# Four slot tiles by one-hot products instead of three; the sums added by halves of the tokens, the products' part last

## What was changed

`LATE` goes from three to four: tile 43 is no longer sent, and its mask lies in the room of `dnB_raw`. `down_e` of tile 45 now waits for the low part of tile 43, which shares its bank, and two low parts stand ahead of the last `keep_actT` instead of one. The third array is read back in halves instead of quarters. All three arrays are added by halves of the tokens, each half waiting only for the same half of the array ahead of it, and the four banks' parts are added behind them; each store follows its bank's part.

```diff
--- before.py
+++ after.py
@@ -43,7 +43,7 @@
 SLOT_TILES = (TOK * TOPK + EXP * (P - 1)) // P
 SLOTS = SLOT_TILES * P
 ROW = D + 2 * TOPK + 1
-PIPE0, RING, SUMS, LATE = 2, 4, 3, 3
+PIPE0, RING, SUMS, LATE = 2, 4, 3, 4
 SENT = SLOT_TILES - LATE
 
 BACK = ((0, 2), (2, 4), (4, 6), (6, 8))
@@ -282,7 +282,7 @@
                    for j, at in enumerate((h_at["sdn_h"][0], h_at["rows"][0], zone_a))]
         assert after("sums_in0") <= h_at["dnB"][0] and after("sums_in1") <= after("rows")
         hits = [sb(f"hits{j}", [P, TOK], F32R, at=at)
-                for j, at in enumerate((h_at["dnB_hi0"][0], h_at["lgx"][0], h_at["lgx"][0] + 4 * TOK))]
+                for j, at in enumerate((h_at["dnB_hi0"][0], h_at["lgx"][0], h_at["lgx"][0] + 4 * TOK, h_at["dnB_raw"][0]))]
         assert after("hits2") <= h_at["who_f"][0] and after("hits0") <= zone_b
         y_h = sb("y_h", [P, LATE, D], F32R, at=after("sums_in2"))
         y_l = sb("y_l", [P, LATE, D], F32R, at=after("y_h"))
@@ -308,7 +308,7 @@
         filled = sem("filled")
         dve_step = sem("dve_step")
         gathered = [sem(f"gathered{i}") for i in range(TILES)]
-        last_sum_loaded, sum_loaded = [*ld_x, ld_norm, ld_up], [ld_const, ld_gate]
+        last_sum_loaded, sum_loaded = ld_x, [ld_const, ld_gate]
         last_tile = [SENT - SUMS + a for a in range(SUMS)]
         sum_zeroed, dest_ready = sem("sum_zeroed"), sem("dest_ready")
         wbd_ready, hid_ready, ssq_ready, msq_ready = map(sem, ("wbd_ready", "hid_ready", "ssq_ready", "msq_ready"))
@@ -343,7 +343,7 @@
         r_sent = [sem(f"r_sent{i}") for i in range(RING)]
         r_in, r_hi, r_lo, r_gu, r_sil, r_act, r_ta, r_act_hi, r_actT, r_dn, r_wd, r_y = map(
             sem, ("r_in", "r_hi", "r_lo", "r_gu", "r_sil", "r_act", "r_ta", "r_act_hi", "r_actT", "r_dn", "r_wd", "r_y"))
-        out_ready, stored = sem("out_ready"), sem("stored")
+        back_added, out_ready, stored = sem("back_added"), sem("out_ready"), sem("stored")
 
         def ring_count(s):
 
@@ -520,8 +520,8 @@
                     sp.dma_start(sums_in[j][:], back).then_inc(sum_loaded[j], 16)
                 else:
                     sp.wait_ge(r_gu, SLOT_TILES)
-                    for g, (t0, t1) in enumerate(BACK):
-                        sp.dma_start(sums_in[j][:, t0:t1], back[:, t0:t1]).then_inc(last_sum_loaded[g], 16)
+                    for h in range(2):
+                        sp.dma_start(sums_in[j][:, 4 * h:4 * h + 4], back[:, 4 * h:4 * h + 4]).then_inc(last_sum_loaded[h], 16)
             ot = t["out"].rearrange("(t p) d -> p t d", p=P)
             for g, (i, j) in enumerate(BACK):
                 sp.wait_ge(out_ready, g + 1)
@@ -1314,22 +1314,28 @@
                     keep_actT(s - 1)
                 pick_row(s)
             late_low(SENT)
+            late_low(SENT + 1)
             keep_actT(SLOT_TILES - 1)
-            late_low(SENT + 1)
             late_low(SENT + 2)
+            late_low(SENT + 3)
 
             def tokens(sums, i, j):
                 return sums[:, i:j].rearrange("p t d -> p (t d)")
 
-            for j in range(SUMS - 1):
-                dve.wait_ge(sum_loaded[j], 32)
-                link(V.tensor_tensor(tokens(res, 0, TILES), tokens(sums_in[j], 0, TILES), tokens(res, 0, TILES), ALU.add))
+            for j in range(SUMS):
+                for h in range(2):
+                    if j == SUMS - 1:
+                        dve.wait_ge(last_sum_loaded[h], 32)
+                    elif h == 0:
+                        dve.wait_ge(sum_loaded[j], 32)
+                    if j:
+                        dve.wait_ge(back_added, 2 * j - 1 + h)
+                    r4 = tokens(res, 4 * h, 4 * h + 4)
+                    V.tensor_tensor(r4, tokens(sums_in[j], 4 * h, 4 * h + 4), r4, ALU.add).then_inc(back_added, 1)
             for g, (t0, t1) in enumerate(BACK):
                 dve.wait_ge(r_dn, SLOT_TILES + g + 1)
-                link(V.tensor_tensor(tokens(res, t0, t1), bank[g][:, :], tokens(res, t0, t1), ALU.add))
-                dve.wait_ge(last_sum_loaded[g], 32)
-                V.tensor_tensor(tokens(res, t0, t1), tokens(sums_in[SUMS - 1], t0, t1), tokens(res, t0, t1),
-                                ALU.add).then_inc(out_ready, 1)
+                dve.wait_ge(back_added, 2 * SUMS - 1 + g // 2)
+                V.tensor_tensor(tokens(res, t0, t1), bank[g][:, :], tokens(res, t0, t1), ALU.add).then_inc(out_ready, 1)
 
 
         @block.tensor
```

## The computation

```python
h = hidden_states.reshape(-1, 256)                     # 1024 tokens
probs = softmax(h @ router_w.T)
top_vals, top_idx = top_k(probs, 4)
top_vals = top_vals / maximum(top_vals.sum(-1, keepdims=True), 1e-09)
comb = zeros((1024, 16)).at[arange(1024)[:, None], top_idx].add(top_vals)
g = einsum('nh,ehi->eni', h, w_gate)                   # 16 experts, 176 inner features
u = einsum('nh,ehi->eni', h, w_up)
y = einsum('eni,eih->enh', silu(g) * u, w_down)
routed = einsum('enh,ne->nh', y, comb)
...
return x + routed + sg * shared                        # x: the residual
```

## Baseline

| what | us |
|---|---|
| median of three runs (lowest, highest) | 334.24 (333.41, 334.87) |
| the profiled execution: its own time, its span | 336.96, 335.2 |
| TensorE, VectorE, ScalarE, GpSimd busy in the span | 297.5, 225.6, 182.3, 158.1 |
| mask of one late tile on VectorE; copy of the token numbers of a sent tile | 0.84; 0.15 |
| low part `y_l` of a late tile on VectorE | 0.48 |
| VectorE idle ahead of the first sum, until 322.10 | 3.42 |
| store of a quarter of the result, from issue to landing | 2.1 |

### Profiler output for the unedited kernel

How to read it: one execution, slowest core, us unless ns; L and a number is a source line. 1 busy time by engine, 2 the same in 40 slices (tenths; PEclk the granted TensorE clock), 3 DMA queues, 4 the chain that set the end, 5 groups by cost and what they waited for, 6 DMA issues and landing times.

```text
span 335.2 us, 7453 instructions
## 1 busy us (share of the span) xinstructions
PE 297.5 (89%) x2553; PEld 259.1 (77%) x2553; DVE 225.6 (67%) x615; ACT 182.3 (54%) x400; POOL 158.1 (47%) x124
## 2 busy tenths in 40 slices
PE   0899898999999999898799997699998999998950
PEld 0368686776889989796588897499998899998850
DVE  3487898852464476776865888766676566666856
ACT  1356746854555537475555555356665566665500
POOL 3700164751000354500377776737776677776500
PEclk9999999999999999999999999899999999999995
DMA  5384000009999918940144339238887878887793
GB/s 151 107 280 145 2 2 5 2 2 274 288 236 383 396 67 158 349 170 2 64 129 146 119 113 334 67 73 134 131 130 106 133 120 132 130 131 123 120 309 137
DMA packets 46751, 49.42 MB, mean 147 GB/s; under 512 B 4908, under 2 KB 45036, under 8 KB 46716
## 3 DMA queue, kind: packets, MB, share of 16 engines
q1 hardware_dynamic: 38588, 38.70, 39.1%
q0 software_dynamic: 8128, 10.25, 20.1%
HBM read 27.86 MB, written 21.07 MB: 146 GB/s over the span
## 4 chain that ended last, share of the span: by engine, by line
PE 49%; DVE 14%; DMA 13%; POOL 9%; issue 9%; ACT 4%; POOLq 0%; SPq 0%; ACTq 0%; DVEq 0%
PE bank L1345 19%; PE quad L1345 18%; POOL slots_d L604 8%; DMA slot_rows<-slots_d 6%; PE quad L1665 3%; DMA sums_in<-sum_d 3%; DVE g_sb L1100 2%; DMA slots_d<-rows,slot 2%; DVE dnA_l L1301 1%; PE quad L1421 1%; DMA sum_d<-y,dest 1%; DMA wgath<-in_cond_w,cond_rows 1%; PE bank L1701 1%; PE bank L1702 1%; PE bank L1689 1%
## 5 line engine op out<-in xcount | busy, mean ns | idle before, releaser
L620 POOL DMA_INDIRECT sum_d<-y,dest x44 | 68.7, 1562 | 30.8 <-issue 12.7
L604 POOL DMA_INDIRECT slots_d<-rows,slot x32 | 34.5, 1079 | 12.7 <-issue 9.4
L1345 PE MATMUL quad<-e_gu_h,e_in_h 128*128 x94 | 35.0, 372 | 0.7 <-DVE e_in_l L1266 0.7
L1345 PE MATMUL quad<-e_gu_h,e_in_l 128*128 x94 | 30.9, 329 | 0.0
L1345 PE MATMUL quad<-e_gu_l,e_in_h 128*128 x94 | 30.8, 328 | 0.0
L889 ACT ACTIVATE sil<-quad 128x176 f32<-128x176 f32 x47 | 14.9, 318 | 27.0 <-PE quad L1345 27.0
L1266 DVE TENSOR_TENSOR e_in_l<-quad,e_in_h 128x256 fp32r<-128x256 f32 x47 | 19.9, 423 | 13.0 <-ACT e_in_h L885 13.0
L1272 DVE TENSOR_TENSOR act<-sil,quad 128x128 f32<-128x128 f32 x47 | 13.5, 288 | 20.9 <-ACT sil L889 20.7
L548 POOL TENSOR_TENSOR ex<-ex,rtotal 128x512 f32<-128x512 f32 x8 | 10.2, 1273 | 34.9 <-DVE rtotal L1041 34.9
L897 ACT ACTIVATE y<-bank,wd 128x256 f32<-128x256 f32 x44 | 20.9, 475 | 7.8 <-PE bank L1702 7.8
L1665 PE MATMUL quad<-consts,slot_rows 128*128 128x128 f32 x94 | 19.0, 283 | 4.5 <-DMA slot_rows<-slots_d 4.4
(11 more groups left out here) (330 smaller groups left out, 1012.9 us busy)
## 6 DMA issues: line engine op xcount, KB each, us to landing
slot_rows<-slots_d SPq DMA_DIRECT2D x47, 132.5 KB
e_gu<-in_e_gu SPq DMA_DIRECT2D x8, 704.0 KB, 9.7
slots_d<-fill SPq DMA_DIRECT2D x5, 1060.0 KB, 11.7
sum_d<-fill SPq DMA_DIRECT2D x3, 1152.0 KB, 14.9
dnA<-in_e_dn SPq DMA_DIRECT2D x2, 1024.0 KB, 8.2
sums_in<-sum_d SPq DMA_DIRECT2D x2, 1024.0 KB, 8.4
sgu<-in_s_gu SPq DMA_DIRECT2D x10, 128.0 KB, 3.7
res<-in_x SPq DMA_DIRECT2D x2, 512.0 KB, 3.9
```

The costliest lines, as they stand in the source:

```text
L604: pool.indirect_dma_start(slots_d, bass.IndirectOffsetOnAxis(slot[:, i * TOPK + k:i * TOPK + k + 1], 0), rows[:, i, :], None, bounds_check ...
L620: pool.indirect_dma_start(sum_d[s % SUMS], bass.IndirectOffsetOnAxis(dest[:, s:s + 1], 0), y[:, s % RING, :], None, bounds_check=TOK + P - ...
L1345: ins = MM(out, a_, b_, start=start and j == 0, stop=stop and j == len(parts) - 1, **kw)
```

## Forecast, written ahead of the run

The tail was taken as bound by the way through DRAM and VectorE behind it, not TensorE. Earlier landing 2.07, additions 0.5, stores -0.3 made about 2.3 us less: 332.0 us, range 330.6 to 333.7.

## Timing with the edit

The kernel now needs 0.53% less time.

The changed kernel takes 332.35 us against 334.52 for the kernel before (medians of 18 runs each); the ratio is 0.9947 with a 95% interval of 0.9924 to 0.997. By these ratios the change is worth some 1.8 to 2.4 us. Every ratio here compares fast runs alone, taken side by side in one batch, so it need not be the quotient of the two medians beside it.

What follows compares the result with a forecast made beforehand.

Steps and rivals of the forecast that it cites:

- The main cause: Tail, way through DRAM: with tile 43 out, the chain that ends the kernel hangs on the tile before, 2.07 us earlier.
- the 16 more products: TensorE in the tail: even at a full 0.27 us each they end by 327.7, when the banks are first wanted.
- the landing moves with the start: Read-backs of the arrays: each should start and land about 2.07 us earlier, the second array at 322.85.
- The term of the additions: VectorE's last work: pieces no longer wait for the one just ahead, about 7.2 us, half a microsecond less.
- The stores: End of the tail: the last store comes perhaps 0.3 us later because the four stores come closer together.
- The feared case: Third array's read-back: if its halves still land near 327.3, the end is about 0.5 us ahead of before, at 333.7.

## Review

### Why the prediction was right, and where its mechanism was too simple

**The outcome.** Forecast was 332.0 us, 2.3 less than before, with a range of 330.6 to 333.7; measured was 332.35, 2.2 less by the medians, and 1.8 less by the ratio of 0.9947 (interval 1.0 to 2.5).

**The main cause.** Taking tile 43 off the way through DRAM makes most of the gain, by the times: with the fourth late tile alone, and the additions as before, the kernel took 331.94 us against 334.04 (ratio 0.9940). With the new order of the additions alone it took 333.38 against 334.04 (0.9988); the intervals of the two, 0.9903 to 0.9976 and 0.9957 to 1.002, overlap a little. What VectorE's last work waits for is the landing of the second array of sums. Counted from ScalarE's weighing of tile 44, a point that both kernels share, it moved from 10.18 us (9.35 with the new order alone) to 7.43 and 7.60 in two profiles of the changed kernel, and 7.95 with the fourth tile alone. The whole tail, from that weighing to the end of the span, was 20.46 us before, 17.25 and 17.37 with the whole change, but 19.14 with the fourth tile alone and 19.19 with the new order alone: in the profiled execution of the fourth tile alone, the slowest of its twelve, part of the earlier landing was lost again to a wait for TensorE (0.95 us, see the 16 more products below), and there the tail does not set the two halves of the change apart.

**The step that was too simple: the landing moves with the start.** The prediction took the time from issue to landing as fixed, so that a start 2.07 us earlier would be a landing 2.07 earlier. The start did move by 2.12 us (from 0.71 to 2.83 ahead of the weighing of tile 44). But the traces say that start and traffic (one send fewer on the DMA engines) both count, and that each moves the landing by something like a microsecond. The four combinations, one profile to a number, as the landing of the second array behind that weighing:

| | 44 sends | 43 sends |
|---|---|---|
| read-backs start as before | 10.18 and 9.35 us | 8.39 us |
| read-backs start a tile earlier | 8.35 us | 7.43, 7.60 and 7.95 us |

Along a row, one send fewer is worth 0.4 to 0.9 us with the early start and 1.0 to 1.8 with the late one; down a column, the earlier start is worth 0.4 to 1.0 with 43 sends and 1.0 to 1.8 with 44. Together they make 1.4 to 2.8, which happens to lie around the 2.07 that was forecast from the start alone: that this term came out right is partly luck. The upper left is the kernel before and the new order alone (first read-back 0.71 and 1.06 ahead of the weighing), the lower right the changed kernel twice and the fourth tile alone. The upper right is the changed kernel with its read-backs held back (332.10 us against 334.04, ratio 0.9974); the lower left is the changed kernel with a send more that nobody reads (332.24 against 333.94, ratio 0.9979). The times of these two do not separate start from traffic, since both intervals reach beyond 1 and overlap the changed kernel's; the split rests on the landings, and these scatter too: by 0.17 us between the two profiles of the changed kernel, by 0.83 between the two in the upper left. The durations point the same way and scatter as well: the second read-back took 7.11 us with the sends mostly done, 8.22 beside them in the changed kernel and 9.14 beside one send more; with 44 sends and the late start it was 8.73 and 7.99. That GpSimd's and the sync engine's transfers run on the same DMA engines and interleave is what the Trainium skill states (DMA: Bandwidth & Descriptors, "Issuing engines are not separate DMA queues"); the traces are in line with it, with 10.26 to 10.82 us from the first issue to the second landing in three profiles with 43 sends and 11.26 beside one more, and with a busy share of the DMA engines of 1.14, all of them taken, from 314.30 to 315.60 us, where the changed kernel's last send and its first two read-backs run together.

**The term of the additions: right mechanism, a little small.** Forecast was half a microsecond from pieces that no longer wait for the piece just ahead. From landing to the last addition VectorE took 7.72 us before and 7.03 after, 0.69 less, and 7.03 too where the order was changed alone. In the old order each bank's part and its quarter of the third array were tied, and these eight pieces took 5.39 us (327.25 to 332.64); in the new one the two halves of the third array and the four banks' parts take about 4.7 (7.03 less some 2.3 for the second array).

**The stores.** Forecast was that 0.3 is given back; from VectorE's last addition to the end of the span it was 2.56 us before and 2.79 after, so 0.23.

**The 16 more products.** Forecast was that they end before the banks are wanted. They do: the last began at 323.07, the first bank's part at 324.43. The margin is smaller than it looks. In three of five profiles with four late tiles TensorE's clock fell for part of the products, to a granted 0.51 where the table by stretch separates it, behind an idle time of 1.29 to 1.45 us at the new wait for tile 43's low part; in the other two, both of the changed kernel, it stayed full behind 1.29 us. With the fourth tile alone and the old order of additions, which wants the banks as soon as two arrays are added, VectorE then waited 0.95 us for TensorE, and needed 8.64 us from landing to last addition where the changed kernel needs 7.03. With the banks' parts last the same fall costs nothing: with the read-backs held, the products began at 315.34 and the last at 323.93, and the banks were wanted at 324.72. So the new order does a second thing that the prediction did not see: it hides the fourth tile's products when the clock falls, which in such an execution makes it worth some 1.6 us (8.64 less 7.03) and not 0.7. How often the clock falls no run here shows.

**The feared case.** The way to no gain that the prediction named was the third array landing as late as before. It did not: its read-back was issued 4.84 us behind the weighing of tile 44 instead of 7.52, and VectorE went through the second and third array without a gap (4.63 us for four halves).

**What stays open.** The two first profiles differ by 5.5 us, of which 2.29 lie ahead of the tail; there TensorE waits for rows of slot tiles at different tiles from run to run, and no run here told why. The tails alone differ by 3.2 us, more than the times do (1.0 to 2.5 by the interval), since the kernel before had the slowest landing of all profiles in its one profiled execution.

### What to carry to other kernels

The time from a transfer's issue to its landing is no constant that can be shifted about: when a piece of work leaves a queue, ask both what may now start earlier and what now runs with less beside it, and price the two by holding the start in one run and by adding an idle transfer in another. When a tail has two inputs to the same sums, add the one that is sure to be there first, and last the one whose producer is unsteady, as TensorE's products were here. Where VectorE ends the chain with 0.79 to 0.96 us of waiting left, as in the two profiles of the changed kernel, moving still more off the DMA path can shorten the tail by about that and no more, unless VectorE's own work becomes less; no run here tried it.

### What was unexpected of the hardware

A send of one tile (128 rows of 1 KB, added in DRAM), which landed 3.77 to 4.28 us after its start in the chain of the changed kernel, took until the third read-back's issue at 317.29 when it started at 309.86 beside the read-backs, 7.4 us; and one more send beside the read-backs seems to slow them in turn, by 0.4 to 1.0 us from the first issue to the second landing (11.26 against 10.26 to 10.82). And behind an idle time of 1.29 us TensorE's granted clock fell to 0.51 in some executions and not in others with the same idle time and the same order of TensorE's work: in both profiles of the changed kernel it stayed at 1.00 over the products.
